# Layer normalisations of a four-layer kernel: their sums taken by ScalarE instead of VectorE

## What was changed

It concerns sixteen normalisations, four for each batch: behind the self-attention's projection (`out`), the experts (`place`), the second cross-attention's projection (the normalisation `ssm`) and the state-space layer's projection (`fx`). For the three projections TensorE first multiplies `X` of the batch with the identity into `M_` and then accumulates the projection on it. ScalarE copies `M_` into `X` with the row sums as a by-product; behind the experts VectorE still adds to `X`, and ScalarE reads `X` into a scratch tile for the sums. GpSimd turns sums into negated means, ScalarE squares `X` minus the mean with the row sums as a by-product, GpSimd makes the root and the offset, ScalarE scales. VectorE's bn_stats, bn_aggr, the addition of epsilon and the residual add of these events go away. `STAGES` says in which period and slot of ScalarE each of the three steps falls. The normalisations of the first two layers stay on VectorE. The core of the diff:

```diff
--- before.py
+++ after.py
 }
+STAGES = {
+    "sums": {"out": [(20, 0), (36, 0), (50, 0), (67, 0)], "place": [(28, 1), (44, 1), (56, 1), (71, 1)], "ssm": [(58, 0), (64, 3), (74, 0), (83, 0)], "fx": [(73, 3), (81, 3), (89, 3), (98, 3)]},
+    "squares": {"out": [(20, 1), (36, 1), (50, 1), (67, 1)], "place": [(28, 2), (44, 2), (56, 2), (71, 2)], "ssm": [(58, 1), (66, 0), (74, 1), (83, 2)], "fx": [(81, 0), (85, 0), (90, 1), (99, 0)]},
+    "scaled": {"out": [(20, 3), (37, 0), (50, 3), (67, 3)], "place": [(28, 3), (44, 3), (56, 3), (71, 3)], "ssm": [(58, 2), (66, 2), (74, 2), (84, 0)], "fx": [(82, 0), (86, 0), (90, 3), (99, 1)]},
+}
 SSM_P = [64, 72, 80, 89]
 FFN_P = [72, 76, 80, 89]
...
-    first |= {("ssm", b): SSM_P[b] - 6 for b in range(B)}
-    first |= {("fx", b): FFN_P[b] + 9 for b in range(B)}
-    return {name: i for i, name in enumerate(sorted(first, key=first.get))}
+def steps_before(stages, stage, name, b):
+    mine = (*STAGES[stage][name][b], stage, name)
+    return sum((*slot, other, event) < mine for other in stages for event, slots in STAGES[other].items() for slot in slots)
+
+
+def rows_due(stage, name, p, slot):
+    return [b for b in range(B) if STAGES[stage][name][b] == (p, slot)]
+
+
+EVENTS = ("out", "place", "ssm", "fx")
 
...
@@ -679,10 +691,12 @@
                 mm.then_inc(misc_made, 1)
 
             def project_ao(b):
+                pe.wait_ge(bo_added, b + 1)
                 begin("out", b)
+                pe.matmul(M_, ident[:], flat_rows(b), start=True, stop=False, skip_group_check=True)
                 for t in range(T):
                     for c in range(C):
-                        mm = pe.matmul(M_[:, t * E:(t + 1) * E], aoT[:, c, t * P:(t + 1) * P], wo[:, c, :], start=(c == 0), stop=(c == C - 1))
+                        mm = pe.matmul(M_[:, t * E:(t + 1) * E], aoT[:, c, t * P:(t + 1) * P], wo[:, c, :], start=False, stop=(c == C - 1), skip_group_check=True)
                 mm.then_inc(misc_made, 1)
...
             def ctx_scores(b, t, m):
@@ -823,12 +838,15 @@
                 mm.then_inc(summed, 1)
 
             def project_ssm(b):
+                pe.wait_ge(x_summed, T * (b + 1))
+                begin("sout", b)
+                pe.matmul(M_, ident[:], flat_rows(b), start=True, stop=False, skip_group_check=True)
                 pe.wait_ge(gated, 2 * b + 2)
-                begin("sout", b)
                 for t in range(T):
                     for d in range(2):
                         for k in range(C):
-                            mm = pe.matmul(M_[:, (2 * t + d) * P:(2 * t + d + 1) * P], gx[:, d, k, t * P:(t + 1) * P], wout[:, d, k, :], start=(k == 0), stop=(k == C - 1))
+                            mm = pe.matmul(M_[:, (2 * t + d) * P:(2 * t + d + 1) * P], gx[:, d, k, t * P:(t + 1) * P], wout[:, d, k, :],
+                                           start=False, stop=(k == C - 1), skip_group_check=True)
                 mm.then_inc(misc_made, 1)
...
+            def row_mean_of(name, b):
+                e = EVENTS.index(name)
+                pool.wait_ge(row_stats, T * (stats_before("sums", name, b) + 1))
+                pool.tensor_scalar(row_mean[:, e, b], row_sum[:, e, b], -1.0 / E, None, ALU.mult).then_inc(row_offsets, 1)
+
+            def row_root_of(name, b):
+                e = EVENTS.index(name)
+                root, spread_of = row_root[:, e, b], row_square[:, e, b]
+                pool.wait_ge(row_stats, T * (stats_before("squares", name, b) + 1))
+                step(pool.tensor_scalar(spread_of, spread_of, 1.0 / E, EPS, ALU.mult, ALU.add))
+                step(pool.tensor_tensor(root, spread_of, mhalf[:], ALU.pow))
+                if name != "ssm":
+                    pool.tensor_tensor(row_offset[:, e, b], row_mean[:, e, b], root, ALU.mult).then_inc(row_offsets, 1)
                     return
-                scaled[0] += 1
-                step(power)
-                step(pool.tensor_tensor(nmean[:], mv[:, :, 0], rstd[:], ALU.mult))
-                pool.tensor_scalar(nmean[:], nmean[:], -1.0, None, ALU.mult).then_inc(rstd_ready, 1)
-
-            def roots_twice(k):
-                pool.wait_ge(var_ready, k + 1)
-                pool.wait_ge(normed, scaled[0])
-                scaled[0] += 1
...
-                step(pool.tensor_tensor(spread[:], spread[:], mv[:, :, 1], ALU.mult))
+                step(pool.tensor_tensor(row_offset[:, e, b], row_mean[:, e, b], root, ALU.mult))
+                step(pool.tensor_scalar(spread_of, spread_of, -EPS, None, ALU.add))
+                step(pool.tensor_tensor(spread[:], root, root, ALU.mult))
+                step(pool.tensor_tensor(spread[:], spread[:], spread_of, ALU.mult))
                 step(pool.tensor_scalar(spread[:], spread[:], EPS, None, ALU.add))
                 step(pool.tensor_tensor(spread[:], spread[:], mhalf[:], ALU.pow))
-                step(pool.tensor_tensor(twice[:], rstd[:], spread[:], ALU.mult))
-                step(pool.tensor_tensor(nmean[:], mv[:, :, 0], rstd[:], ALU.mult))
-                step(pool.tensor_scalar(nmean[:], nmean[:], -1.0, None, ALU.mult))
-                step(pool.tensor_tensor(ntwice[:], nmean[:], spread[:], ALU.mult))
-                pool.tensor_scalar(rstd[:], rstd[:], 1.0, None, ALU.add).then_inc(rstd_ready, 1)
+                step(pool.tensor_tensor(twice[:], root, spread[:], ALU.mult))
+                step(pool.tensor_tensor(ntwice[:], row_offset[:, e, b], spread[:], ALU.mult))
+                pool.tensor_scalar(root, root, 1.0, None, ALU.add).then_inc(row_offsets, 1)
...
+            def rows_of(p):
+                for slot in range(CROSS_PER):
+                    for name in EVENTS:
+                        for b in rows_due("sums", name, p, slot):
+                            row_mean_of(name, b)
+                        for b in rows_due("squares", name, p, slot):
+                            row_root_of(name, b)
...
-                for b in due_after("out", p):
-                    root(roots[0])
-                    roots[0] += 1
...
+                rows_of(p)
+                for b in batches(-6, p):
+                    pool.wait_ge(xs_ready, T * (b + 1))
+                    pool.wait_ge(ssm_loaded, SSM_LOADS)
+                    step(pool.tensor_tensor(xs, xs, nw.unsqueeze(1).to_broadcast([P, T, E]), ALU.mult))
+                    pool.tensor_tensor(xs, xs, nb.unsqueeze(1).to_broadcast([P, T, E]), ALU.add).then_inc(xs2_ready, 1)
...
@@ -1629,23 +1640,52 @@
                     act.activation(ex[:, t], lg[:, t], ACT.Exp, bias=lmax[:, t:t + 1], accum_out=den[:, t:t + 1]).then_inc(den_ready, 1)
 
             flat_c = lambda tile: tile.rearrange("p c s -> p (c s)")
-            def scale_rows(name, b, rows, ready):
-                act.wait_ge(rstd_ready, norm_index[name, b] + 1)
-                act.activation(rows[:, 0], X[:, b * T], ACT.Identity, scale=rstd[:, 0:1], bias=nmean[:, 0:1]).then_inc(ready, 1)
-                act.activation(rows[:, 1], X[:, b * T + 1], ACT.Identity, scale=rstd[:, 1:2], bias=nmean[:, 1:2]).then_inc(ready, 1)
-                act.wait_ge(ready, T * (b + 1))
-                act.sem_inc(normed, 1)
+            def sum_rows(name, b, rows):
+                e = EVENTS.index(name)
+                if name == "place":
+                    act.wait_ge(moe_added, b + 1)
+                else:
+                    act.wait_ge(misc_made, misc[{"out": "out", "ssm": "octx", "fx": "sout"}[name], b] + 1)
+                for t in range(T):
+                    x = X[:, T * b + t] if name == "place" else M_[:, t * E:(t + 1) * E]
+                    act.activation(rows[:, t], x, ACT.Identity, accum_out=row_sum[:, e, b, t:t + 1]).then_inc(row_stats, 1)
+                if name != "place":
+                    act.wait_ge(row_stats, T * (stats_before("sums", name, b) + 1))
+                    act.sem_inc(misc_taken, 1)
+
+            def square_rows(name, b, junk):
+                e = EVENTS.index(name)
+                act.wait_ge(row_offsets, steps_before(("sums", "squares"), "sums", name, b) + 1)
+                act.wait_ge(row_stats, T * (stats_before("sums", name, b) + 1))
+                for t in range(T):
+                    act.activation(junk[:, t], X[:, T * b + t], ACT.Square, bias=row_mean[:, e, b, t:t + 1], accum_out=row_square[:, e, b, t:t + 1]).then_inc(row_stats, 1)
+
+            def scale_rows(name, b, rows):
+                e = EVENTS.index(name)
+                act.wait_ge(row_offsets, stats_before("squares", name, b) + 1)
+                for t in range(T):
+                    act.activation(rows[:, t], X[:, T * b + t], ACT.Identity, scale=row_root[:, e, b, t:t + 1], bias=row_offset[:, e, b, t:t + 1]).then_inc(rows_ready, 1)
 
             def scale_twice(b):
-                name = "ssm"
-                act.wait_ge(rstd_ready, norm_index[name, b] + 1)
+                e = EVENTS.index("ssm")
+                act.wait_ge(row_offsets, stats_before("squares", "ssm", b) + 1)
```

(99 more changed lines are left out.)

## The computation

```python
def _layernorm(x, axis=-1, eps=1e-05):
    m = jnp.mean(x, axis=axis, keepdims=True)
    v = jnp.var(x, axis=axis, keepdims=True)
    return (x - m) / jnp.sqrt(v + eps)

x = x + xattn0(ctx, _layernorm(x))            # 16 heads of 16 over 4096 keys, projection Wo
x = x + attn0(_layernorm(x))                  # 16 heads, each query keeps its 64 largest scores, projection Wo
x = x + moe0(_layernorm(x))                   # 8 experts by capacity: x + gate * keep * (n @ We + be)
x = x + xattn1(_layernorm(x), ctx)            # one head of 256 over 4096 keys
n = _layernorm(x)
x = x + n + ssm(_layernorm(n) * w + b)        # two directions, conv, a scan over 16 states, out projection
x = x + tile_ffn(_layernorm(x))               # the largest of 8 signatures picks one of 8 matrices
...
```

## Where the time went without the edit

| | before |
|---|---|
| time, median of 3 runs | 1510.01 us |
| the profiled execution's own time | 1512.98 us |
| its span | 1511.5 us |
| TensorE busy | 1296.2 us (86%) |
| VectorE busy | 1236.0 us (82%) |
| ScalarE busy | 992.5 us (66%) |
| GpSimd busy | 438.3 us (29%) |
| mean granted TensorE clock | 0.917 of full speed |

### Its profile

One profiled execution on the slowest core, in us unless ns is written; L12 is line 12 of the kernel. 1 busy time (PEld: TensorE's weight loads), 2 busy tenths in 40 slices (PEclk: granted clock), 3 DMA queues, 4 the chain that ended last, 5 costly groups with the idle time before them and its releaser, 6 DMA issues. The chain is left out here.

```text
span 1511.5 us, 31798 instructions
## 1 busy us (share of the span) xinstructions
PE 1296.2 (86%) x11784; PEld 801.9 (53%) x11784; DVE 1236.0 (82%) x3853; ACT 992.5 (66%) x1545; POOL 438.3 (29%) x372
## 2 busy tenths in 40 slices
PE   7999899999999998999968698688779689577746
PEld 4555456655665655666644485476357346334213
DVE  1254159999999998999999999999976877788983
ACT  5778678888788886888843454376596578544420
POOL 4011012222322223222221321312533533543440
PEclk9999999999999998999978899789989889677866
DMA  7878321333123311321115123115457256223320
GB/s 165 186 196 264 87 29 30 58 58 57 17 44 57 57 24 36 57 29 30 43 28 162 55 71 98 56 44 154 132 160 187 89 140 182 71 71 111 103 66 7
DMA packets 96857, 132.69 MB, mean 88 GB/s; under 512 B 20193, under 2 KB 80873, under 8 KB 93745
## 3 DMA queue, kind: packets, MB, share of 16 engines
q1 hardware_dynamic: 96688, 130.50, 34.0%
HBM read 124.95 MB, written 5.51 MB: 86 GB/s over the span
## 5 line engine op out<-in xcount | busy, mean ns | idle before, releaser
L1467 ACT ACTIVATE attn_arena<-ps 128x1024 f32<-128x1024 f32 x512 | 497.5, 1025 | 138.2 <-PE ps L466 134.6
L2131 DVE MATCH_REPLACE8 attn_late<-attn_shared,attn_late 128x256 f32<-128x256 f32 x1024 | 411.2, 409 | 0.0
L2128 DVE MAX8 attn_shared<-attn_late 128x8 f32<-128x256 f32 x1024 | 380.8, 414 | 11.4 <-ACT attn_late L1493 10.3
L466 PE MATMUL ps<-attn_arena 32*128 32x256 f32 x4096 | 341.7, 405 | 8.2 <-ACT attn_arena L1467 4.3
L480 PE MATMUL ps<-attn_arena 128*32 128x256 f32 x4096 | 277.7, 388 | 6.9 <-ACT attn_early L1475 3.1
L466 PEld LDWEIGHTS ps<-attn_arena 32*128 32x128 f32 x4096 | 230.1, 187 | 93.9 <-issue 64.6
L1331 POOL TENSOR_SCALAR attn_late<-attn_late 128x512 f32<-128x512 f32 x64 | 95.6, 1494 | 570.9 <-DVE attn_late L2131 570.9
L480 PEld LDWEIGHTS ps<-attn_arena 128*32 128x32 f32 x4096 | 108.7, 109 | 138.3 <-issue 60.5
L1344 POOL TENSOR_TENSOR attn_late<-attn_late 128x1024 f32<-128x1024 f32 x48 | 116.2, 2427 | 103.4 <-DVE ps L1953 100.7
L749 PE MATMUL ps<-attn_arena,attn_q 128*128 128x512 f32 x256 | 129.3, 638 | 11.7 <-DMA attn_arena<-ctxT 11.4
L771 PE MATMUL ps<-attn_arena 128*128 128x256 f32 x512 | 127.3, 394 | 0.0
(11 more groups left out here) (259 smaller groups left out, 1644.4 us busy)
## 6 DMA issues: line engine op xcount, KB each, us to landing
attn_arena<-ctxT SPq DMA_DIRECT2D x124, 256.0 KB, 4.6
attn_arena<-ctx SPq DMA_DIRECT2D x32, 512.0 KB, 4.1
attn_late<-rows SPq DMA_DIRECT2D x256, 64.0 KB, 2.3
attn_arena<-ctxV SPq DMA_DIRECT2D x15, 1024.0 KB, 12.6
attn_late<-maskT SPq DMA_DIRECT2D x20, 512.0 KB, 6.7
attn_late<-wide SPq DMA_DIRECT2D x64, 128.0 KB, 2.8
attn_early<-wide SPq DMA_DIRECT2D x64, 128.0 KB, 3.3
attn_arena<-maskT SPq DMA_DIRECT2D x12, 512.0 KB, 10.4
```

Of the source, the lines that this page charges most:

```text
L466: mm = pe.matmul(ps[:, first + j - 2 * i, u * S:(u + 1) * S], kx[n % 2][rows, k0:k0 + P], qpad[rows, n % GROUPS, b * S:(b + 1) * S], start ...
L1467: act.activation(probs[m % 2][:, 2 * i:2 * i + 2], ps[:, first:first + 2, :], ACT.Exp, scale=1.0 / 16.0).then_inc(exp_done, 1)
L2128: dve.max(top[:, t, turn], s[:, i, t] if turn == 0 else work[:, i, t]).then_inc(picked, 1)
L2131: dve.match_replace(work[:, i, t], top[:, t, turn], s[:, i, t] if turn == 0 else work[:, i, t], LOW).then_inc(picked, 1)
```

## On the chip

Change in run time: -1.4%.

| | before | after |
|---|---|---|
| time, median | 1512.22 us (4 runs, 1509.54 to 1517.35) | 1491.49 us (4 runs, 1489.75 to 1493.47) |
| ratio | | 0.9861, 95% interval 0.9839 to 0.9882 |
| span of the profiled execution (its time) | 1511.5 us (1512.98) | 1490.5 us (1491.98) |
| VectorE busy | 1236.0 us | 1202.7 us |
| ScalarE busy | 992.5 us | 1020.2 us |

A forecast was written before the change was run, and what follows sets the result against it. VectorE's top-64 selection was taken to bound the kernel from a little before 300 to near 1100 us, with no engine full in the tail. 1510 - 12.5 - 6 + 1 + 5 = 1497.5, predicted 1498 us, range 1483 to 1513.

The forecast's parts named there:

- VectorE is the bound while it selects, and its 12.5 us there count whole: Selection stretch: VectorE's top-64 selection runs back to back, so seven normalisations and four adds removed save their full 12.5 us.
- Of the 18 us in the tail a third, 6 us: State-space tail: no engine is full and a freed VectorE mostly waits, so 6 us of 18 us removed are gained.
- VectorE's standing for the projections: nothing: Residual adds: the forecast's sum has no term for VectorE's waits for projections, only for its removed work.
- The last batch's chain: 1 us lost: Last batch, add to scaling: 3.65 us becomes 4.2 us or somewhat more with four ScalarE passes and GpSimd; 1 us lost.
- ScalarE standing for GpSimd between exponentials: 5 us: ScalarE between exponentials: it stands still while GpSimd finishes its large multiplications, taken as 5 us lost.
- 64 passes of near 38 us: ScalarE: 64 added passes of 128x256 at about 0.60 us, near 38 us, go into an engine with gaps.
- the 6 us of the forecast: Whole kernel, cost side of the sum: 1 us in the last batch's chain and 5 us for ScalarE standing still.
- 18.5 us: Whole kernel, gain side of the sum: 12.5 us in the full selection stretch and 6 us in the tail.

## Afterwards

### Why the prediction was right, and which of its terms were not

The forecast was 1498 us, 12 us faster than 1510. Measured were 1491.49 us, 20.7 us faster than 1512.22. The range held it, the direction is right, the size was too small. Gain and cost were both taken too small and the errors partly cancel, so that the total came as near as it did is in part luck.

The main cause of the measured outcome is that VectorE, which bounds the kernel while it selects and whose order sets the tail, is relieved of 30.5 us of work and of standing for projections. With that work put back at the old places as instructions of the same length that nobody uses (dummies), and with the old waits for the projections, the kernel took 1521.31 us against 1494.14 us without them: 27.2 us. The takers of the work cost 9.5 us of it (1521.31 against 1511.85 us of before); the net, 17.7 us in those hours, is the gain.

- **VectorE is the bound while it selects, and its 12.5 us there count whole.** Right. Between the first and the last selection the traces differ by 11.3 us with 11.2 us less of VectorE work, at about 19.5 us of idle time in both, and 12.5 us of dummies that nobody waits for, put back there alone, brought the kernel from 1491.49 us (1494.14 in a repetition) to 1505.18 us. The Trainium skill, Perfetto Trace Analysis, section Optimizing Scalar/DVE Operations, says that when VectorE is saturated it can make sense to hand some of its work to ScalarE; this case's runs agree, with 27.2 us gained for 9.5 us paid.
- **Of the 18 us in the tail a third, 6 us.** Right as a price of the work: 18.0 us of dummies put back in the tail alone made it 5.0 us longer (6.4 us, if the higher clock of the last products is taken out) and the kernel 5.9 us slower.
- **VectorE's standing for the projections: nothing.** This is the step that failed. It is not in the sum, though the row of the adds has 10.9 and 7.8 us of idle time ahead of them, for the second cross-attention's and the state-space projection. Moving the adds took these waits out of VectorE's order. With the waits alone put back in the tail it was 3.5 us longer (461.5 against 458.0; 1494.76 us for the kernel); with work and waits together the tail was 11.5 us longer, 3.0 us more than one by one, 1.4 us of it by the clock of the last products.
- **The last batch's chain: 1 us lost.** Mis-sized. From the projection's end to the scaling it took 3.75 us before and 3.66 us after. Four passes were taken at 0.60 us each, 2.4 us; they took, as one starts before the other ends, 0.85 us for the two copies with sums and 1.10 us for the two squarings, 1.95 us, so that the second trip to GpSimd is paid for. The identity product that adds `X` took 2.01 us ahead of the projection and not in the shadow of the gating, but the projection behind it took 2.77 us where it had taken 3.80, at a granted clock of 0.65 against 0.50. All in all, 0.4 us of the lead of 21.4 us at the last scan were lost to the end.
- **ScalarE standing for GpSimd between exponentials: 5 us, and 64 passes of near 38 us that cost nothing by themselves.** The cost is there, the reason given is not, and ScalarE's busy time rose by 27.7 us only. ScalarE waited 3.4 and 2.7 us for means and offsets of twelve events each and 6.1 us for the offsets of the other four, less than the 52.4 us that it waited for GpSimd before (40.7 and 11.7 us, since GpSimd then waited for VectorE). What the runs show instead is a cost of the passes themselves: without the squarings alone, 15.5 us of ScalarE's busy time, the kernel took 1485.09 us, 6.4 us less, of which 2.8 us behind the last scan, half of those by a higher clock there. All added work together costs 9.5 us, against the 6 us of the forecast.

So gain and cost were both taken too small, 18.5 us for 27.2 and 6 us for 9.5, and the larger error is on the side of the gain. How far the 9.5 us are TensorE's adds, ScalarE's passes or GpSimd's small operations was not separated beyond the squarings.

One effect in the tail stands neither in the forecast nor in the experiments. One VectorE product of two SBUF tiles took 1.6 to 2.7 us in place of 0.7 where GpSimd multiplied at the same time, three times before and once after. That is 3.0 us of the 4.1 us by which VectorE's busy time in the tail fell beyond the 18.0 us removed (22.1 us in all). How much of the tail's gain of 7.6 us comes of it was not tested.

### What to carry to other kernels

When work leaves an engine that runs in order, two things leave with it: its length, and every wait that stood in front of it. Read the idle time ahead of the rows that move as well as their busy time. The length is worth its full price only where the engine is full: here 12.5 us of work were worth 11 to 14 us in the full stretch, and 18.0 us were worth 5 to 6.4 us where VectorE was busy 77 of 100 us. Behind that, the engine that takes the work over has a price even when it is idle a third of the time, since its passes lie between others that are waited for: squarings that kept ScalarE busy for 15.5 us cost 6.4 us, 1.4 us of it a matter of the clock at the end.

Before durations in a profile are added up, look at the starts: instructions of one engine can overlap, and then their sum is more than what they cost. A mean can also hide two kinds of case, as the last section shows.

### What the runs showed of the hardware that was not expected

- The sum as a by-product of a ScalarE pass is an instruction of its own, 202 ns behind a copy of 128x256 out of PSUM and 190 ns behind a squaring, but it overlaps the pass before it and the one behind it by about 0.1 us each. From start to start it is 505 ns for squarings with their sums and 503 ns for scalings without one (medians). So against a scaling the sum shows no cost here; a squaring without a sum was not run. Copies with sums follow one another at 372 ns out of PSUM and at 413 ns out of SBUF. The Trainium skill, Perfetto Trace Analysis, section Optimizing Scalar/DVE Operations, puts ScalarE's overhead of an access lower for PSUM than for SBUF (about 51 and 93 ns); the rows agree, with 41 ns between the two.
- A VectorE product of two SBUF tiles of 128x512, the same line in both kernels, took 1318 ns in the mean of eight before and 946 ns after, with nothing of it changed. The mean hides two kinds: most take 694 ns, but where GpSimd runs a product of SBUF tiles at the same time they take 1636 to 2718 ns, three of eight before and one of eight after. First VectorE, then GpSimd, in the kernel before:

```profile
1083.90 2.72 DVE L1933 TENSOR_TENSOR attn_early<-attn_early 128x512 f32<-128x512 f32 x1
```

```profile
1083.28 5.54 POOL L1344 TENSOR_TENSOR attn_late<-attn_late 128x1024 f32<-128x1024 f32 x2
```

The eight traces agree: this line takes over 700 ns nowhere else than beside such a GpSimd product. The 62 products into PSUM of 128x1024, with their sources in SBUF, take 1233 ns in the median and up to 3395 ns beside one.
- The kernel's time scattered less with VectorE relieved: 1489.75 to 1495.20 us in eight runs of the changed kernel, against 1506.93 to 1521.22 us in 24 runs of the kernel before beside the experiments, and 1503.23 to 1512.18 us in ten runs with the dummies in the selection stretch. Why was not tested.
